# Making the search's high-digit mask by a matmul, and taking the larger exponent before a single exponential

## The edit

Search: the mask is no longer made by VectorE. The high digit d of an edge's source is split into a = d >> 3 and b = d & 7. Against a column's digits A and B, TensorE computes -((a-A)^2 + (b-B)^2) times 2^110 as one matmul with 31 used rows of a 32-row group: rows of a, of b, of a^2 + b^2, and a row of ones, against constant coefficients. The planes a, b and a^2 + b^2 are computed by VectorE in eight instructions spread over the first stage, stored to memory, and loaded as rows before each search by 15 DMAs. The coefficients are computed once, behind the first stage.

Attention: exp(x + s) and exp(y + 0.2 s), with their maximum taken behind, become max(x + 0.8 s, y) on VectorE, and then one exponential with the bias 0.2 s on ScalarE. VectorE runs two units ahead with the first of its two instructions, where it ran one ahead.

```diff
                 for g in range(RINGX):
                     load_low(g)
+                load_digits()        # 15 dma_start: digit_rows <- digit_planes, behind wait_ge(digits_blank, layer + 1)
                 for g in range(RINGX, NX):
                     load_low(g)
...
+                if i == 2 * DIGITS_AT:
+                    scalar.wait_ge(src_listed, 5)
+                    for w, plane in enumerate((digit_a[:, :], digit_b, digit_q)):
+                        scalar.dma_start(digit_planes[w:w + 1, :].rearrange("a (p l) -> p (a l)", p=P), plane).then_inc(low_stored, 16)
...
                 def exponents(u):
                     i, h = divmod(u, NB)
                     n = (supers[i][1] - supers[i][0]) * P
-                    if h == 0:
-                        scalar.wait_ge(window_copied, 4 * (layer * NS + i + 1))
-                    if layer or u >= 3:
-                        scalar.wait_ge(masked, unit0 + max(u - 2, 0))
-                    scalar.activation(e_ring[:, u % 3, 0:n], x_rows[:, i % 2, 0:n], ACT.Exp, bias=scores[:, h, 0:1])
-                    if u >= 2:
-                        scalar.wait_ge(weighed, unit0 + u - 1)
-                    scalar.activation(f_ring[:, u % 2, 0:n], y_rows[:, i % 2, 0:n], ACT.Exp, bias=slope_src[:, h:h + 1]).then_inc(exped, 1)
+                    scalar.wait_ge(weighed, unit0 + u + 1)
+                    scalar.activation(e_ring[:, u % 3, 0:n], e_ring[:, u % 3, 0:n], ACT.Exp, bias=slope_src[:, h:h + 1]).then_inc(exped, 1)
...
+                step, odd = divmod(i - DIGITS_AT, 2)
+                if not odd and 0 <= step < 8:
+                    list_digits(step)
...
+            def blank_digits():
+                vector.memset(digit_rows[:, :], 1.0).then_inc(digits_blank, 1)
+
+            vector.wait_ge(turned_back, NQ)
+            vector.wait_ge(bank_filled, NU)
+            blank_digits()
...
+            vector.tensor_scalar(digit_coef[:, :], coef_f[:, 0, :, :].rearrange("p h j -> p (h j)"), BAR, None, ALU.mult).then_inc(dve.up(), 1)
...
-                    vector.tensor_scalar(low_hot[:, slot, 0:n * P], low_ring[:, g % RINGX, 0:n * P], iota_col[:, 0:1], None, ALU.is_equal)
-                    vector.tensor_tensor(high_off[:, slot, :, :], column_of[:, :, 0:XG],
-                                         high_of[:, g * XG:(g + 1) * XG].unsqueeze(1).to_broadcast([P, NB, XG]), ALU.not_equal).then_inc(low_made, 1)
+                    vector.tensor_scalar(low_hot[:, slot, 0:n * P], low_ring[:, g % RINGX, 0:n * P], iota_col[:, 0:1], None,
+                                         ALU.is_equal).then_inc(low_made, 1)
...
                 def weigh(u):
-                    i = u // NB
+                    i, h = divmod(u, NB)
                     n = (supers[i][1] - supers[i][0]) * P
-                    vector.wait_ge(exped, unit0 + u + 1)
-                    vector.tensor_tensor(e_ring[:, u % 3, 0:n], e_ring[:, u % 3, 0:n], f_ring[:, u % 2, 0:n], ALU.max).then_inc(weighed, 1)
+                    if h == 0:
+                        vector.wait_ge(window_copied, 4 * (layer * NS + i + 1))
+                    if u >= 3:
+                        vector.wait_ge(masked, unit0 + u - 2)
+                    vector.scalar_tensor_tensor(out=e_ring[:, u % 3, 0:n], in0=x_rows[:, i % 2, 0:n], scalar=steep_src[:, h:h + 1],
+                                                in1=y_rows[:, i % 2, 0:n], op0=ALU.add, op1=ALU.max).then_inc(weighed, 1)
...
+                tensor.wait_ge(digits_landed, DIGIT_LOADS * (layer + 1))
...
-                    tensor.matmul(bank[:, 0:NB * XG], lhsT=bar_b[:, :], rhs=high_off[:, g % RINGL, :, :].rearrange("p h j -> p (h j)"),
+                    quarter, col = divmod(g, QGROUPS)
+                    rows = slice(quarter * QROWS, (quarter + 1) * QROWS)
+                    tensor.matmul(bank[:, 0:NB * XG], lhsT=digit_rows[rows, col * P:(col + 1) * P], rhs=digit_coef[rows, :],
                                   start=True, stop=False, skip_group_check=True)
```

More of the change, by code:

```diff
@@ L61, in edge_network @@
     G, RING, RINGB, RINGO, AHEAD = 8, 3, 4, 3, 2
+    DIGITS_AT = 20
     W = F + 2
@@ L110, in edge_network @@
     NX = len(xgroups)
+    QROWS, QUARTERS = 32, 4
+    QGROUPS = -(-NX // QUARTERS)
+    BAR = 2.0 ** 110
+    digit_loads = [(w, q, 0, XG, q * QGROUPS, min((q + 1) * QGROUPS, L // XG)) for w in range(3) for q in range(QUARTERS)]
+    digit_loads += [(w, QUARTERS - 1, 0, L % XG, NX - 1, NX) for w in range(3) if L % XG]
+    DIGIT_LOADS = 16 * len(digit_loads)
+    assert 3 * XG < QROWS and QROWS * QUARTERS == P and NB <= 64
     RINGX, RINGL = 4, 3
@@ L125, in edge_network @@
     low_rows = nc.dram_tensor("low_rows", (1, P * L), BF16).ap()
+    digit_planes = nc.dram_tensor("digit_planes", (3, P * L), BF16).ap()
     side_table = nc.dram_tensor("side_table", (NP + P, 2), F32).ap()
@@ L144, in edge_network @@
         chunk_i, row_t_i = sb("chunk_i", [P, CB], I32), sb("row_t_i", [P, NT], I32)
-        bar_b = sb("bar_b", [P, P], BF16)
         digit_row, column_of = sb("digit_row", [P, P], BF16), sb("column_of", [P, NB, ROWS], BF16)
@@ L158, in edge_network @@
         srcT_i = late[:, 2 * BL:2 * BL + L].bitcast(I32)
-        high_of = sb("high_of", [P, NX * XG], BF16)
         neg_wide, ad_wide = late[:, 0:BL], late[:, BL:2 * BL]
@@ L163, in edge_network @@
         src_ints, tops = ad_wide[:, 0:L].bitcast(I32), ad_wide
+        digit_a = sb("digit_a", [P, L], BF16)
+        digit_b, digit_q = (ad_wide.bitcast(BF16)[:, a * BL:a * BL + L] for a in range(2))
+        digit_coef, coef_rows = sb("digit_coef", [P, NB * XG], BF16), sb("coef_rows", [P, QROWS])
         run_top = neg_wide
@@ L209, in edge_network @@
         windows = sb("windows", [P, NT, 2])
-        slope_src = sb("slope_src", [P, NB])
+        slope_src, steep_src = sb("slope_src", [P, NB]), sb("steep_src", [P, NB])
         src_high_b, src_low_b = sb("src_high_b", [P, NB], BF16), sb("src_low_b", [P, NB], BF16)
@@ L227, in edge_network @@
         spare = ring_b[:, RINGB * G * P:]
+        digit_int = turned[:, NP - L:].bitcast(I32)
+        digit_f = turned[:, NP - L:]
+        assert RING * G * F + RINGH * NB * ROWS // 2 + L <= NP
         chunk_edges = spare[:, 0:RINGE * 2 * P].bitcast(I32).rearrange("p (s a e) -> p s a e", s=RINGE, a=2)
@@ L242, in edge_network @@
         at += RINGL * XG * P // 2
-        high_off = work[:, at:at + RINGL * XG * NB // 2].bitcast(BF16).rearrange("p (s h j) -> p s h j", s=RINGL, j=XG)
+        digit_rows = work[:, at:at + QGROUPS * P // 2].bitcast(BF16)
+        at += QGROUPS * P // 2
+        coef_f = work[:, at:at + 2 * NB * XG].rearrange("p (s h j) -> p s h j", s=2, j=XG)
+        coef_i = work[:, at + 2 * NB * XG:at + 2 * NB * XG + 2 * NB].bitcast(I32).rearrange("p (a h) -> p a h", h=NB)
+        coef_h = work[:, at + 2 * NB * XG + 2 * NB:at + 2 * NB * XG + 7 * NB].rearrange("p (a h) -> p a h", h=NB)
         FD = TILES * P
@@ L248, in edge_network @@
         e_ring = work[:, 4 * FD:7 * FD].rearrange("p (s e) -> p s e", s=3)
-        f_ring = work[:, 7 * FD:9 * FD].rearrange("p (s e) -> p s e", s=2)
         a_ring = ring_b[:, 0:RINGA * FD].rearrange("p (s e) -> p s e", s=RINGA)
@@ L352, in edge_network @@
         pq_made, p_added, q_copied = sem("pq_made"), sem("p_added"), sem("q_copied")
[L353 to L356, removed]
+        rows_counted, ends_made, starts_made = (sem(n) for n in ("rows_counted", "ends_made", "starts_made"))
+        path_made, link_spread, src_listed = (sem(n) for n in ("path_made", "link_spread", "src_listed"))
+        digits_blank, digits_landed = sem("digits_blank"), sem("digits_landed")
         att_turned, att_t_copied, att_made, att_copied = (
@@ L447, in sync_program @@
                     sync.wait_ge(bank_filled, NU)
-                    sync.wait_ge(low_stored, 16)
+                    sync.wait_ge(low_stored, 64)
                 def load_low(g):
@@ L458, in load_low, with load_digits @@
                                    low_rows[:, c0 * P:c1 * P].to_broadcast([P, (c1 - c0) * P])).then_inc(low_landed[g % RINGX], 16)
+                def load_digits():
+                    sync.wait_ge(digits_blank, layer + 1)
+                    for w, quarter, j0, j1, g0, g1 in digit_loads:
+                        row, n = quarter * QROWS + w * XG + j0, g1 - g0
+                        plane = digit_planes[w, :]
+                        if j1 == XG:
+                            piece = plane[g0 * XG * P:g1 * XG * P].rearrange("(g j e) -> j g e", j=XG, e=P)[j0:j1, :, :]
+                        else:
+                            piece = plane[g0 * XG * P:(g0 * XG + j1) * P].rearrange("(g j e) -> j g e", g=1, e=P)
+                        at = (g0 - quarter * QGROUPS) * P
+                        sync.dma_start(digit_rows[row:row + j1 - j0, at:at + n * P].rearrange("p (g e) -> p g e", e=P), piece).then_inc(
+                            digits_landed, 16)
                 for g in range(RINGX):
```

(90 more changed lines are left out.)

## What the kernel has to compute

```python
h = x @ W
a_src = h @ att_src
a_dst = h @ att_dst
e = a_src[src] + a_dst[dst]
e = jnp.where(e > 0, e, NEG_SLOPE * e)            # NEG_SLOPE = 0.2
m = jax.ops.segment_max(e, dst, num_segments=n_nodes)
ex = jnp.exp(e - m[dst])
denom = jax.ops.segment_sum(ex, dst, num_segments=n_nodes)
alpha = ex / denom[dst]
out = jax.ops.segment_sum(alpha[:, None] * h[src], dst, num_segments=n_nodes)
```

## Baseline

| what | value |
|---|---|
| median of three runs | 5053.4 us (5049.61 to 5058.66) |
| profiled execution, its time and its span | 5045.22 us, 5044.0 us |
| TensorE matmul busy | 82% of the span |
| VectorE busy | 80% |
| ScalarE busy | 56% |
| GpSimd busy | 44% |
| searches | about 2,463 to 2,697 us and 3,755 to 3,990 us |
| attention, 3,000 to 3,200 us | VectorE busy 199.66, ScalarE 185.15, TensorE 174.14 of 200 us |
| first stage, 400 to 3,000 us (with the first search in it) | TensorE 2178.10, VectorE 1920.02 of 2,600 us |
| product with the counts, L1278 | 784 times, 1186 ns each, idle before it 2.7 us in all |
| one search, 2,500 to 2,690 us | 128 loads of 320 KB, 3.7 us from issue to landing, queue q1 at 68.4% of the 16 DMA engines |

### Profiler output for the unedited kernel

How to read it: one execution, slowest core, us unless ns; L and a number is a source line. 1 busy time by engine, 2 the same in 40 slices (tenths; PEclk the granted TensorE clock), 3 DMA queues, 4 the chain that set the end, 5 groups by cost and what they waited for, 6 DMA issues and landing times. The chain is left out here.

```text
span 5044.0 us, 98878 instructions
## 1 busy us (share of the span) xinstructions
PE 4119.1 (82%) x35974; PEld 3686.4 (73%) x35974; DVE 4054.3 (80%) x6352; ACT 2808.0 (56%) x3925; POOL 2194.8 (44%) x2116
## 2 busy tenths in 40 slices
PE   4588888888888888886686888888878688888884
PEld 3577777777777777774565888888866578888884
DVE  4477767777777677674796999999959699999997
ACT  2244444444444444442202899999930089999996
POOL 7777777777777777776204000111110220011111
PEclk7799999999999999998797999999979899999997
DMA  5577777777777777776373221222116512122221
GB/s 173 167 213 215 216 203 210 206 217 221 202 213 218 202 212 217 201 219 173 120 229 106 53 64 56 62 69 60 56 59 230 163 45 64 56 66 62 62 61 50
DMA packets 764481, 717.53 MB, mean 142 GB/s; under 512 B 97095, under 2 KB 632703, under 8 KB 764152
## 3 DMA queue, kind: packets, MB, share of 16 engines
q10 hardware_dynamic: 383138, 309.51, 22.6%
q1 hardware_dynamic: 313078, 268.87, 17.7%
q0 software_dynamic: 67936, 135.03, 9.1%
HBM read 536.76 MB, written 176.36 MB: 141 GB/s over the span
## 5 line engine op out<-in xcount | busy, mean ns | idle before, releaser
L558 POOL DMA_INDIRECT ring_a<-Q_table,late x1563 | 1653.0, 1058 | 477.8 <-issue 467.9
L1611 PE MATMUL ps<-tab_flat,ring_b 128*128 128x129 f32 x12152 | 1500.9, 282 | 73.9 <-DVE ring_b L1278 71.4
L1611 PEld LDWEIGHTS ps<-tab_flat,ring_b 128*128 128x128 f32 x12152 | 1437.6, 197 | 115.6 <-DVE ring_b L1278 113.3
L1267 DVE TENSOR_TENSOR work<-work 128x1024 f32<-128x1024 f32 (+1 forms) x784 | 931.9, 1189 | 44.1 <-ACT work L814 40.6
L811 ACT ACTIVATE work<-work,scores 128x1024 f32<-128x1024 f32 (+1 forms) x784 | 879.6, 1122 | 142.1 <-DVE ring_b L1278 118.7
L1278 DVE SCALAR_TENSOR_TENSOR ring_b<-work,ring_a 128x1024 f32<-128x1024 f32 (+1 forms) x784 | 929.6, 1186 | 2.7 <-PE ps L1611 2.0
L1483 PEld LDWEIGHTS ps<-work,tab_flat 128*128 128x128 bf16 x7936 | 795.2, 142 | 178.9 <-issue 174.1
L1483 PE MATMUL ps<-work,tab_flat 128*128 128x49 bf16 x7936 | 875.2, 273 | 0.0
L1063 DVE TENSOR_TENSOR_SCAN work<-ring_b,work,ps 128x512 f32<-128x512 bf16 x391 | 498.4, 1275 | 464.2 <-PE ps L1456 462.8
L814 ACT ACTIVATE work<-work,slope_src 128x1024 f32<-128x1024 f32 (+1 forms) x784 | 868.1, 1107 | 0.0
L1090 DVE TENSOR_TENSOR tab_flat<-digit_of,ring_b 128x1280 bf16<-128x1280 bf16 x806 | 646.1, 802 | 164.8 <-PE ps L1483 159.7
(11 more groups left out here) (247 smaller groups left out, 4668.3 us busy)
## 6 DMA issues: line engine op xcount, KB each, us to landing
work<-low_rows SPq DMA_DIRECT2D x312, 320.0 KB, 3.7
ring_b<-rank_rows ACTq DMA_DIRECT2D x194, 512.0 KB
run_max<-tab_flat ACTq DMA_DIRECT2D x194, 512.0 KB
ring_a<-counts SPq DMA_DIRECT2D x98, 896.0 KB, 5.0
work<-P_compact SPq DMA_DIRECT2D x787, 64.0 KB
work<-P_compact ACTq DMA_DIRECT2D x776, 64.0 KB
counts<-ring_a ACTq DMA_DIRECT2D x62, 784.0 KB
ring_a<-Q_table,late POOLq DMA_INDIRECT x1563
```

The lines of the kernel that those rows point to most:

```text
L558: pool.indirect_dma_start(out=q_ring[:, g % RING, j - j0, :], out_offset=None, in_=Q_table, in_offset=bass.IndirectOffsetOnAxis(ap=srcT_i[ ...
L1267: vector.tensor_tensor(e_ring[:, u % 3, 0:n], e_ring[:, u % 3, 0:n], f_ring[:, u % 2, 0:n], ALU.max).then_inc(weighed, 1)
L1611: m = tensor.matmul(sums_of(tau), lhsT=a_ring[:, u % RINGA, (tau - a) * P:(tau - a + 1) * P], rhs=tab[:, h, 0:F + 1], start=(h == 0 and (t ...
```

## A guess before measuring

The prediction took a VectorE-TensorE loop to bound the search, VectorE the attention and TensorE the first stage. It summed 5053 - 53 (search) - 7 (shorter start) + 4 (added work) = 4997 us, 8 times in 10 between 4968 and 5028.

## On the chip

New time over old: 1.0161, so slower.

The changed kernel takes 5139.81 us (median of 9 runs, 5123.5 to 5148.22), beside 5053.08 us for the kernel before (10 runs, 5044.02 to 5075.07). The ratio is 1.0161, 95% interval 1.0142 to 1.018: slower by about 87 us, where 4997 us was forecast. The profiled executions have spans of 5129.8 and 5044.0 us, so the two traces hold the whole difference of 85.8 us.

A forecast was written before the change was run, and what follows sets the result against it.

The forecast's parts named there:

- buys almost nothing: Attention: the 868 us of exponentials that ScalarE loses gain almost nothing, since VectorE is the limit.
- The shorter starts: Attention: VectorE's idle time shrinks, mostly its wait on the second exponential at a layer's start; -7 us.
- the change leaves both there: Attention: VectorE keeps two instructions of about 1.19 us to a unit, same elements and two fp32 inputs.
- the way to the other side: Attention and searches: scalar operand 6% longer, +56 us, digit rows 20 us late before each search; 5090 us; slower overall 0.06.
- hardly an idle moment: Attention: VectorE is the limit, with hardly an idle moment before either of its two instructions of about 1.19 us.
- a loop across VectorE and TensorE: Search: loop of about 2.5 us spans two groups, 1.25 us a group for 1.42; -53 us over 314 groups.
- +4 us: Added work: eight digit instructions in the TensorE-bound first stage, coefficients and blanking during gather waits; +4 us in all.
- the loads of the digit rows: Before the searches: these loads fit in front of them, within the +4 us counted for added work.

## Afterwards

### Why the prediction was wrong

**The main cause.** The forecast said that the attention keeps VectorE's two instructions of about 1.19 us to a unit, that taking an exponential from ScalarE buys almost nothing, and that only 7 us of idle time shrink. VectorE was indeed the limit. The shorter starts gave 4.6 us of the 7. What failed is "the change leaves both there": it kept the number of VectorE's instructions, but made the step from each to the next longer. The two attentions took 95.4 us more. With the attention alone put back to two exponentials the kernel took 5047.56 us, where the changed kernel takes 5139.81.

Two costs make it up, both in VectorE's new first instruction.

- Its wait. With a ring of three tiles and a lead of two units, the tile it writes is released by the product that VectorE issued just before. Waiting for the instruction just in front takes away the overlap of the two: 1.25 us from start to start, where it was 1.13 without the wait. With a ring of four tiles, and nothing else changed, the attentions took 66.6 us less and the kernel 5070.66 us. With the like wait put into the kernel before, and nothing else, it took 5154.43 us in place of 5046.35; the step there became 1.32 us, so that run shows that the wait costs, and not how much it costs in the changed kernel. This is the larger cost.
- Its column operand. Adding 0.8 s from a column, one value to a partition, takes 1.285 us where the maximum of two tensors took 1.221. With a constant in its place it took 1.22 us, the attentions 46.2 us less, and the kernel 5096.14 us.

The two gains make 112.8 us, 17.4 more than the attentions lost, because the change had also taken something away, which the forecast put at almost nothing. In the kernel before, VectorE's maximum had to wait for ScalarE's second exponential. In 276 of the 554 steps from a full product to the full maximum right behind it, the maximum started right after the exponential of its unit ended, mostly 0.03 us after, and the step was then mostly 1.20 us and not 1.14:

```profile
3052.68 1.22 DVE L1278 SCALAR_TENSOR_TENSOR ring_b<-work,ring_a 128x1024 f32<-128x1024 f32 x1
3052.72 1.13 ACT L814 ACTIVATE work<-work,slope_src 128x1024 f32<-128x1024 f32 x1
3053.88 1.23 DVE L1267 TENSOR_TENSOR work<-work 128x1024 f32<-128x1024 f32 x1
```

These steps cost the kernel before 22 us over 1.135 us each. The waits of the changed kernel cost it 67 us by the same count, and with the ring of four tiles 1 us was left. So, as an estimate from these steps, ScalarE's freed time did buy some 22 us, and the wait for the product ate them and 45 more.

With both costs gone the attentions still took 1901.5 us, 48.3 more than before. GpSimd's preparation of some gathers then took 11.5 us in place of 0.94, and VectorE waited 52.6 us in the two attentions for work that stood behind them.

The forecast had named the column operand as the way to the other side, at 6% and 56 us, together with loads 20 us late before each search, and put that case at 5090 us; the operand was 5% and about 47 us. It had no term for the wait. The diff shows it: a wait of an engine on its own counter, whose value is reached by the instruction ahead of it. The note that VectorE had "hardly an idle moment" was read as a floor, when instructions that overlap in the record (1.22 us long, 1.15 us apart) still have something to lose.

The Trainium skill, page "VectorE: DVE Perf Modes", section "The DRAIN you can't avoid", tells of eight tensor_copy in a chain that took 13.88 us with a semaphore after each and with one after the last alone, and says that "the semaphore costs nothing extra here". For the instructions of this case that does not hold: the wait alone moved the median step from 1.15 to 1.32 us in the kernel before, and its removal moved it from 1.25 to 1.13 us in the changed one. The measurement decides.

**The search: right in kind, too large.** The forecast was a loop across VectorE and TensorE of 1.25 us a group in place of 1.42, -53 us over both searches. Measured were 218.1 and 213.1 us where it had been 226.0 and 224.2, so -19.0 us. The loop was real: VectorE waited 61.1 us for TensorE before its maxima, 253 times. The term was mis-sized: the median group took 1.35 us and not 1.25. Two things that the rows of before could not show have a part in it. The digit matmul on 32 rows lets the first score matmul start 0.30 us behind it and not 0.21, which makes TensorE's group 0.10 us longer; on 128 rows it was 0.21 us again. And VectorE waited 13.3 us for loads, which took 4.3 us where they had taken 3.7 while the DMA engines went from 0.70 to 0.75 share. They do not explain all of it: with the digit matmul on 128 rows the two searches still took 418.1 us, 21 more than the forecast, with 15.7 us of waits for loads in them, and with these waits down to 5.0 us but the matmul on 32 rows they took 420.4. What holds the rest stays open. In four other kernels with the same search the two took 420.4 to 426.6 us together, so this trace was the worst of them and -24 to -30 us is the more typical gain.

**The added work: the digit loads did not quite fit.** The forecast counted +4 us and let the loads of the digit rows hide in front of the searches. From the last scan to the first search it took 101.8 us and not 94.5; in all six kernels with the digit work it took 101.8 to 103.5 us, and in the two without it 94.5 and 95.0. VectorE's 10 us of blanking and coefficients, 2379.67 to 2389.75 us, were done before the first gathers of the node rows landed, so those did hide. But VectorE had the first of these rows 26.6 us behind the last scan and not 19.2, which is the whole difference. In that stretch the DMA engines were busier, as this window of the kernel after shows, where the same 20 us behind the last scan had a share of 0.35 before:

```profile
2380.00:2400.00 20.00, 0.00 (x0) 0.00 (x0) 9.57 (x17) 0.00 (x0) 9.60 (x10) 0.56 0.90 142
```

```profile
2395.42 8.71 DMA ring_a<-run_max,end_i
```

The second line, of the chain of waits, is a gather that took 8.71 us to land. The median of these gathers was 2.6 us in both kernels. The digit pieces were on the way at the same time. That they are the reason is argued from the overlap; no run moved them. In front of the second search nothing was lost, 86.6 us against 89.3.

**The first stage.** Its last scan started 8.8 us later. This can't be put down to the eight digit instructions: in the kernel before with one more wait in the attention, which has no digit work, the same scan started at 2394.1 us, later still, and in the other runs of the changed first stage anywhere from 2381 to 2416 us.

### What to carry to other kernels

Before moving work between engines, look at the step from start to start on the engine that sets the pace, not at the durations: a wait of an engine for its own last instruction, which a ring one tile too short brings in, cost 0.12 us each time here, and in another kernel 0.17, and hardly shows in a list of waits. Where the engine writes the ring's tile a lead of two units ahead, three tiles are enough for the data, but only the fourth lets the tile written be one that was released by an earlier instruction than the one just ahead: the lead plus two. And when an engine that is almost never idle is the limit, giving another engine less to do is worth little, here some 22 us for 868 us of exponentials; its own instructions count, with the kind of their operands and what they wait for.

### What the runs showed of the hardware that was not expected

- VectorE's SCALAR_TENSOR_TENSOR on 1024 fp32 elements took 1.22 us with a constant and 1.285 us (1.275 with the ring of four tiles) with a column of one value to a partition.
- In these attentions an instruction of VectorE that waited for nothing just ahead of it started 1.13 us after one that is 1.22 us long; if it waited for that one, it started 1.25 us after it, and 1.32 us in a kernel where it has a second wait.
- GpSimd's preparation of a gather, 0.94 us by itself, took more than 5 us 25 times in the kernel with both the constant and the ring of four tiles, often 11.5 and at most 16.65, while VectorE ran these instructions on SBUF sources without a gap and with a constant as their scalar. Mostly it ended just behind VectorE's next instructions with a source in PSUM, else when VectorE had run out of work. With the wait for the instruction ahead kept and the same constant, the longest in the attentions was 1.99 us; with the column kept and no such wait 3.24; in the kernel before 3.27. So either of the two, the wait or the column, kept it short; why is not shown. The Trainium skill, page "SBUF — State Buffer", section "SBUF: two separate sides", tells of GpSimd being kept from writing descriptors while VectorE holds the port pair that they share. The trace agrees in kind, 11.5 us against 0.94, and it lasted over some ten VectorE instructions in a row; which property of these instructions keeps the pair taken is not shown here.
- A matmul of 490 columns on 32 rows took 362 ns and one on 128 rows 367 ns, but the 128-row matmul behind it started 0.30 us after the first and 0.21 us after the second.
